# When a fused transformer and state-space kernel loads its weights, and in which order its scan turns and copies

## The chip, the cores and the metric

The kernel runs on all 8 cores of one Trainium2 chip. Each core works on one of the eight sequences, 4096 tokens of 1024 features, and runs the same program on it; the cores exchange nothing. The metric is the device time of the slowest core, in microseconds. The engines are named as in the profile: PE is the matmul engine (PEld its weight load), DVE the vector engine, ACT the scalar engine, POOL the GpSimd engine, SP the engine that here only issues DMAs. "PEclk" is the share of PE's full clock that was granted; its two levels are 1.2 and 2.4 GHz.

## What is computed

Two "macaron" layers, cut from the reference:

```python
x = x + 0.5 * ffn(layernorm(x))          # 1024 -> 4096 -> 1024, gelu, low-rank terms folded into the weights
x = x + attn(layernorm(x))               # one head of 1024, rotary, causal softmax, output projection
x = x + 0.5 * ffn(layernorm(x))
x = x + 0.5 * spectral(layernorm(x))     # fft, a complex matrix, inverse fft: one real 1024 x 1024 matrix M
x = x + mamba(layernorm(x))              # in-projection, conv of 16, scan over 8 heads of 256, gate, norm, out-projection,
                                         # t = y / sqrt(1 + y*y), t @ W_nl + b_nl + x
x = x + 0.5 * spectral(layernorm(x))
```

## The kernel before

The program is a row of phases. Between two phases stands `retire`, which clears the semaphores and makes all engines meet. Within a phase every engine has its own list of instructions, written out by hand, which it takes strictly in order; semaphores tie the lists together. So what an engine does late is late for everything behind it in its list.

- **First feed-forward (`Ffn0`, "f0a").** Eight blocks of 512 tokens. In a block PE multiplies with the first weights (line 554, 256 matmuls of 128x512), ACT applies gelu, then PE multiplies with the second weights (line 583). In the last block the first weights, the tile `f0a_w1` of 64 KB on each partition, are not read any more once line 554 is done. `Ffn0` has a hook, `late`, that POOL calls at that moment; the second feed-forward uses it to load the tables of the spectral phase, the first does not use it.
- **Projections (`phase_qkv`).** POOL first issues three DMAs that cast from f32 to bf16 on their way: `wv` and `wprojt` (2 MB each as bf16) into the tile that will hold the keys, `wqkt` (4 MB) into its own. PE turns the first four normalised tiles of tokens (line 346), then multiplies `wv` with `wprojt` (line 838, 128 matmuls; ACT copies the product, line 901), so that the attention yields the projected output at once; a bias follows (line 846), then q and k (line 864) and v (line 875) for eight blocks of 512 tokens. q and v go to memory, the keys stay.
- **Attention (`phase_softmax`).** 32 tiles of 128 queries; the first 16 take one pass over the keys, the others two. PE makes scores (line 1114), ACT the exponentials, PE turns them (line 1132) and multiplies with v (line 1148). V (8 MB) is loaded back by eight DMAs of 1 MB that POOL issues at the start. For each tile SP issues q (line 1084), x (line 1088) and the store of the result (line 1092). Beside this, POOL folds the spectral weights in eight steps (`weight_fold`, lines 1041 to 1052) at the tiles 10, 12, ... 24; SP issues 2 MB for each step, ahead of that tile's q and x.
- **Scan (`phase_ssd`).** 32 chunks of 128 tokens, in 38 iterations, since each chunk runs through a pipeline: iteration n scans chunk n, gates and turns chunk n-1, projects chunk n-2, applies W_nl to chunk n-3, normalises chunk n-4, and puts chunk n-6 through M. PE's order in iteration n is: `turn_bc(n+1)` (four small transposes, lines 2102 to 2105), `y(n,0)`, `y(n,1)` (lines 2144 and 2147), the turn of a normalised tile, `decay(n+1)` and `scores(n+1)` (lines 2113 and 2119), `spectral(n-6,0)` (line 2214), `y(n,2)`, `y(n,3)`, then turns, `out_proj`, `update`, `exponent`, `spectral(n-6,1)` and `nonlin(n-3)` (line 2202). DVE's order is: `copy_bc(n+1)` (lines 2388 to 2391, four small copies of what `turn_bc` left), `gated(n,0)`, `gated(n,1)` (line 2429), `make_gm` (line 2418), `make_ce` (line 2398), `last(n-6,0)` (line 2471), `gated(n,2)`, `gated(n,3)`, `make_bw` (line 2408), `grow`, `soft` (line 2448), `residual` (line 2463), `ln.stats` (lines 312 and 315). `decay` needs `copy_bc`, ACT's `exp_l` (line 2281) needs `decay`, `make_ce` needs `exp_l`. Two PSUM banks go round among `y`, `spectral`, `update` and `nonlin`; so `spectral(n-6,0)` waits until `gated(n,0)` has emptied its bank, and `y(n,3)` until `last(n-6,0)` has. POOL's list of an iteration ends and begins with `ln.root` (lines 322 to 327), which follows `ln.stats`, and `x_b` (line 2042), a sum of two tiles in SBUF.
- **The scan's weights.** The out-projection's 16 pieces of 512 KB go through five slots; SP issues a piece (line 1948) when ACT has scaled the one that held its slot (`wo_fold`, line 2377). ACT scales eight pieces at the end of iteration 0 and eight at the end of iteration 1. In SP's list the eight pieces stand ahead of the input `xs` of chunk n+2, and `turn_bc` of that chunk waits for it. W_nl and M are loaded by POOL in the phase's prologue.

Of the kernel before, what the change touches and what calls it, by code (L numbers as in the profile page):

```python
# [10 lines left out]
BF16 = mybir.dt.bfloat16  # L11
# [6 lines left out]
T = 4096  # L18
# [698 lines left out]
def phase_qkv(g, kt, src):  # L717
# [3 lines left out]
    wqk = g.S("qkv_wqk", [128, 8 * 2048], BF16)  # L721
    wv = g.S("qkv_wv", [128, 8 * 1024], BF16)
    wvn, wpj = kt[:, 0:8192], kt[:, 8192:16384]
# [11 lines left out]
    wload = [dma_sig(g, f"qkv_w_load{i}", 1) for i in range(3)]  # L735
# [14 lines left out]
    with nc.Block() as block:  # L750
        @block.gpsimd
        def _(h):
            h.dma_start(out=wvn.rearrange("p (k d) -> p k d", k=8),
                        in_=dr["wv"].rearrange("(k p) d -> p k d", p=128)).then_inc(*wload[0].inc)
            h.dma_start(out=wpj.rearrange("p (k d) -> p k d", k=8),
                        in_=dr["wprojt"].rearrange("(k p) d -> p k d", p=128)
                        ).then_inc(*wload[1].inc)
            h.dma_start(out=wqk[:, :].rearrange("p (k d) -> p k d", k=8),
                        in_=dr["wqkt"].rearrange("(k p) d -> p k d", p=128)
                        ).then_inc(*wload[2].inc)  # L760
# [66 lines left out]
        def _(h):  # L827
            for t in range(4):
                ln.turn(h, t, 6 + t % 2)
            h.wait_ge(*wload[0](0))  # L830
            h.wait_ge(*wload[1](0))
            for m in range(8):
                for half in range(2):
# [3 lines left out]
                    for k in range(8):  # L837
                        mm = h.matmul(ps[n % 4][:, :],
                                      wvn[:, k * 1024 + m * 128:k * 1024 + m * 128 + 128],
                                      wpj[:, k * 1024 + half * 512:k * 1024 + half * 512 + 512],  # L840
                                      start=(k == 0), stop=(k == 7))
# [8 lines left out]
            h.wait_ge(*wload[2](0))  # L850
# [33 lines left out]
        def _(h):  # L884
# [7 lines left out]
            for t in range(4):  # L892
                ln.normal(h, t)
                if t > 0:
                    copy(t - 1)
            copy(3)
            for m in range(8):
                for half in range(2):
                    n = m * 2 + half
                    h.wait_ge(*f_mm(m, half))  # L900
                    h.activation(out=wv[:, m * 1024 + half * 512:m * 1024 + half * 512 + 512],
                                 in_=ps[n % 4][:, :], func=AF.Identity).then_inc(*f_act.inc)
            for b in range(8):
# [55 lines left out]
def phase_softmax(g, kt, src, dst):  # L959
# [23 lines left out]
    v = g.S("sm_v", [128, 32 * 1024], BF16)  # L983
# [14 lines left out]
    fold_at = {10 + 2 * k: k for k in range(8)}  # L998
# [29 lines left out]
    with nc.Block() as block:  # L1028
        @block.gpsimd
        def _(h):  # L1030
# [24 lines left out]
            for i in range(8):  # L1055
# [10 lines left out]
        def _(h):  # L1066
            h.dma_start(out=fs[:, :], in_=dr["dft_sign"]).then_inc(*fs_in.inc)
            for t in range(NT + 2):
                if t - 1 in fold_at:
# [11 lines left out]
                if t < NT:  # L1081
                    if t >= 4:
                        h.wait_ge(*s_mm(of_unit[last_of[t - 4]][-1]))
                    h.dma_start(out=q[:, (t % 4) * 1024:(t % 4) * 1024 + 1024],
                                in_=dr["q_hbm"][t]).then_inc(*q_in[t % 4].inc)
                    if t >= 4:
                        h.wait_ge(*x_out[t % 4](t // 4 - 1))
                    h.dma_start(out=x_of(t), in_=src[t * 128:(t + 1) * 128, :]
                                ).then_inc(*x_in[t % 4].inc)
# [701 lines left out]
def phase_ssd(g, src, dst, lnrs, dtraw):  # L1791
# [127 lines left out]
    with nc.Block() as block:  # L1919
        @block.sync  # L1920
        def _(h):
# [12 lines left out]

            h.dma_start(out=ea, in_=dr["alog_bc"]).then_inc(*small[0].inc)
# [670 lines left out]
```

## Time and profile before

| | us |
|---|---|
| three runs | 4710.6, 4713.19, 5405.51 (median 4713.19) |
| the profiled execution | 4709.17, of which the slowest core's span 4707.6 |
| spans of the eight cores | 4683.4 to 4707.6, granted clock 0.962 to 0.967 |
| busy share of the span | PE 90%, PEld 45%, DVE 38%, ACT 32%, POOL 29% |
| DMA | mean 100 GB/s, share of 16 engines 27.0% for SP's queue, 3.8% for POOL's casting queue |

All rows and times are of core 4, the slowest; times within the span are counted from its first instruction. The highest of the three runs is set aside, as it was disturbed. In a line of the timeline the first number is the start, the second how long the group took, then engine, line of the kernel, operation, what was written and read, and the count; in brackets stand the idle time before it and what ended it.

### The profile page before, as it was taken

To read this page: it belongs to the slowest core of one execution; us is meant where nothing else is said; L and a number is where in the kernel's file an instruction comes from. 1 tells how busy PE (TensorE), PEld (TensorE's weight loads), DVE (VectorE), ACT (ScalarE), POOL (GpSimd) and SP (SyncE) were. 2 spreads that over 40 slices of the span, in tenths; PEclk is the share of its full clock that TensorE was granted. 3 is DMA by queue.
4 is the path that set the end of the run, shared out by engine and by line. 5 is a ranking of instruction groups with operands and counts; after the bars stand their busy time and mean duration, and the time that the engine had idled before them with its cause. 6 is when DMAs were issued, how large, how long until landed. Compare 5 with 4: busy or idle time off the path is not lost. (4 is left out here: it accounts for less than half of the span.)

```text
span 4707.6 us, 69091 instructions; the slowest of 8 cores (4683.4 to 4707.6 us)
## 1 busy us (share of the span) xinstructions
PE 4251.1 (90%) x24076; PEld 2112.2 (45%) x24076; DVE 1776.9 (38%) x3210; ACT 1498.3 (32%) x2289; POOL 1382.8 (29%) x1300
## 2 busy tenths in 40 slices
PE   6999999969996999799999999899899948888888
PEld 2444444424443444344444444444466624444444
DVE  5411111016553454471111100444145435666664
ACT  2222222112221222222222221444344445554544
POOL 1111111015543420002111111333000036777775
PEclk8999999979997999899999999999999959999999
DMA  7511111163327431282111113633212161222221
GB/s 226 181 54 59 59 54 54 41 121 119 114 95 241 170 109 47 79 280 96 54 63 66 56 45 113 154 128 124 98 50 55 55 190 63 90 82 84 84 82 59
DMA packets 168237, 470.35 MB, mean 100 GB/s; under 512 B 26176, under 2 KB 50752, under 8 KB 167264
## 3 DMA queue, kind: packets, MB, share of 16 engines
q1 hardware_dynamic: 149056, 430.01, 27.0%
q0 software_dynamic: 18848, 35.93, 3.8%
q8 instruction: 205, 3.36, 0.3%
q14 instruction: 128, 1.05, 0.1%
HBM read 342.76 MB, written 140.18 MB: 103 GB/s over the span
## 5 line engine op out<-in xcount | busy, mean ns | idle before, releaser
L554 PE MATMUL p<-sb_f0b_xlt,sb_mamba_xlt 128*128 128x512 bf16 x2048 | 451.3, 382 | 17.3 <-DVE sb_mamba_xlt L654 9.0
L554 PE MATMUL p<-sb_f0a_xlt,sb_f0a_w 128*128 128x512 bf16 x2048 | 450.3, 382 | 17.7 <-DVE sb_f0a_w L654 9.3
L583 PE MATMUL p<-sb_f0a_w,sb_f0a_ht 128*128 128x512 bf16 x1792 | 390.9, 379 | 2.5 <-DVE sb_f0a_xr L687 2.5
L583 PE MATMUL p<-sb_f0b_w,sb_f0b_ht 128*128 128x512 bf16 x1792 | 390.9, 379 | 0.5 <-DVE sb_f0b_xr L687 0.3
L609 ACT ACTIVATE sb_f0a_ht<-p,sb_f0a_b 128x512 bf16<-128x512 f32 x256 | 175.9, 687 | 523.2 <-PE p L554 523.2
L609 ACT ACTIVATE sb_f0b_ht<-p,sb_f0b_b 128x512 bf16<-128x512 f32 x256 | 175.9, 687 | 515.8 <-PE p L554 515.7
L554 PEld LDWEIGHTS p<-sb_f0b_xlt,sb_mamba_xlt 128*128 128x128 bf16 x2048 | 200.5, 98 | 264.0 <-issue 29.0
L554 PEld LDWEIGHTS p<-sb_f0a_xlt,sb_f0a_w 128*128 128x128 bf16 x2048 | 200.3, 98 | 263.6 <-issue 28.4
L1114 PE MATMUL p<-sb_kt,sb_sm_q 128*128 128x512 bf16 (+3 forms) x1152 | 247.7, 374 | 35.9 <-DMA sb_sm_q<-q_hbm 35.8
L583 PEld LDWEIGHTS p<-sb_f0a_w,sb_f0a_ht 128*128 128x128 bf16 x1792 | 174.2, 98 | 210.8 <-issue 3.4
L583 PEld LDWEIGHTS p<-sb_f0b_w,sb_f0b_ht 128*128 128x128 bf16 x1792 | 174.3, 98 | 208.4 <-issue 0.9
L1148 PE MATMUL p<-sb_sm_v,sb_sm_pt 128*128 128x512 bf16 x1056 | 247.7, 384 | 5.4 <-DVE sb_sm_pt L1209 5.4
L1400 PE MATMUL p<-sb_sp_wz,sb_mamba_xlt 128*128 128x512 bf16 x1024 | 233.7, 388 | 11.8 <-DVE sb_mamba_xlt L1512 11.8
L1638 PE MATMUL p<-sb_mamba_wx,sb_mamba_xlt 128*128 128x512 bf16 x1024 | 241.1, 379 | 0.1
L864 PE MATMUL p<-sb_qkv_xlt,sb_qkv_wqk 128*128 128x512 bf16 x1024 | 223.7, 379 | 13.6 <-ACT sb_qkv_xlt L887 9.9
L2180 PE MATMUL p<-sb_sd_wo,sb_sd_gt 128*128 128x512 bf16 x1024 | 234.8, 383 | 0.0
L953 DVE SCALAR_TENSOR_TENSOR sb_qkv_tmp<-p,sb_qkv_bqk,sb_qkv_cs 128x512 f32<-128x512 f32 x256 | 173.7, 744 | 133.0 <-PE p L864 132.4
L1174 ACT ACTIVATE sb_sm_p<-p,sb_sm_st 128x512 bf16<-128x512 f32 (+2 forms) x144 | 92.0, 648 | 381.2 <-DVE sb_sm_st L1202 381.2
L687 DVE SCALAR_TENSOR_TENSOR sb_f0a_xr<-p,sb_f0a_xr 128x512 f32<-128x512 f32 x64 | 43.2, 690 | 369.9 <-PE p L583 331.6
L687 DVE SCALAR_TENSOR_TENSOR sb_f0b_xr<-p,sb_f0b_xr 128x512 f32<-128x512 f32 x64 | 43.5, 690 | 368.8 <-PE p L583 328.1
L1114 PEld LDWEIGHTS p<-sb_kt,sb_sm_q 128*128 128x128 bf16 x1152 | 111.6, 101 | 156.4 <-issue 49.0
L1061 POOL TENSOR_TENSOR sb_sm_x<-sb_sm_x,sb_attn_b 128x1024 f32<-128x1024 f32 x32 | 75.1, 2346 | 335.7 <-DMA sb_sm_x<-xa_hbm 335.7
(280 smaller groups left out, 6730.2 us busy)
## 6 DMA issues: line engine op xcount, KB each, us to landing
sb_sd_xs<-xs_hbm SPq DMA_DIRECT2D x32, 560.0 KB, 4.3
sb_f0a_ln_xin<-x SPq DMA_DIRECT2D x32, 512.0 KB, 5.4
sb_f0a_xr<-x SPq DMA_DIRECT2D x32, 512.0 KB, 4.4
xa_hbm<-sb_f0a_xr SPq DMA_DIRECT2D x32, 512.0 KB, 2.7
sb_qkv_ln_xin<-xa_hbm SPq DMA_DIRECT2D x32, 512.0 KB, 4.6
sb_sm_x<-xa_hbm SPq DMA_DIRECT2D x32, 512.0 KB, 7.2
xb_hbm<-sb_sm_x SPq DMA_DIRECT2D x32, 512.0 KB, 3.0
sb_sm_fold_w<-dft_w SPq DMA_DIRECT2D x32, 512.0 KB, 6.3
```

Of the source, the lines that this page charges most:

```text
L554: mm = h.matmul(ps[n % 4][:, :], self.w1[:, k * 4096 + ht * 128:k * 4096 + ht * 128 + 128], xl[:, k * 512:(k + 1) * 512], start=(k == 0), ...
L583: mm = h.matmul(ps[4 + half][:, :], self.ht[:, k * 512 + i * 128:k * 512 + i * 128 + 128], self.w2[:, k * 1024 + half * 512:k * 1024 + hal ...
L609: h.activation(out=self.ht[:, ht * 512:(ht + 1) * 512], in_=ps[(b * 32 + ht) % 4][:, :], func=AF.Gelu, bias=self.b1[:, ht:ht + 1]).then_in ...
L687: h.scalar_tensor_tensor(xr[:, half * 512:half * 512 + 512], ps[self.o_bank(b, i, half)][:, :], 0.5, xr[:, half * 512:half * 512 + 512], o ...
L864: mm = h.matmul(ps[qk * 2 + part][:, :], wqk[:, k * 2048 + m * 128:k * 2048 + m * 128 + 128], xl[:, k * 512:(k + 1) * 512], start=(k == 0) ...
L953: h.scalar_tensor_tensor(tmp[qk * 4 + j][:, :], src_ps[:, :], bias, cs_, op0=ALU.add, op1=ALU.mult).then_inc(*rot.inc)
L1114: mm = h.matmul(ps[j][:, 0:w], q[:, (tq % 4) * 1024 + c * 128:(tq % 4) * 1024 + c * 128 + 128], kt[:, c * T + a * 128:c * T + e * 128], st ...
L1148: mm = h.matmul(ps[4 + half][:, :], pt[:, c0:c0 + 128], v[:, k * 1024 + half * 512:k * 1024 + half * 512 + 512], start=(k == units[u][1]), ...
L1174: h.activation(out=p[:, c0:c0 + w], in_=ps[j][:, 0:w], func=AF.Exp, bias=col(u, NM), accum_out=col(u, BS + j)).then_inc(*ex.inc)
L1400: mm = h.matmul(ps[2 + n % 3][:, :], xlv[:, k, b, r, :], wzv[:, k, q * 512:q * 512 + 512], start=(k == 0), stop=(k == 7))
L1638: mm = h.matmul(ps[n % 2][:, 0:w], xlv[:, k, b, r, :], wv[i][:, k, :], start=(k == 0), stop=(k == 7))
L2180: mm = h.matmul(ps[3 + 3 * j][:, :], gt[:, (n % 2) * 2048 + c * 128:(n % 2) * 2048 + c * 128 + 128], wo[:, c * 1024 + j * 512:c * 1024 + j ...
```

## The change

Five things are moved; the arithmetic stays as it was.

1. The first feed-forward gets the hook: POOL loads the three weights of the projections into the dead tile `low` (once `f0a_w1`) as soon as the last block's first matmuls are done; `wv` now comes in eight pieces of 128 columns. Afterwards V takes the same tile.
2. In `phase_qkv` the product of `wv` and `wprojt` comes first; the turns of the first four tiles stand between its later groups, and ACT's and DVE's lists follow that.
3. In `phase_softmax` V is loaded one piece after the other: two at the start, one at each of the tiles 2, 6, ... 22. The eight folds move from the tiles 10 to 24 to the tiles 15 to 29, and q and x stand ahead of the folds' DMAs in SP's list.
4. In the scan's prologue SP issues the pieces of the out-projection's weight earlier and `xs` of chunk 2 before the loop; ACT scales the pieces in twos and threes between its other work of iterations 0 and 1. POOL loads W_nl in iteration 0 and M in iteration 3.
5. In the scan's loop `turn_bc` and `copy_bc` of chunk n+2 stand late in iteration n (behind `spectral(n-6,1)` and `soft(n-2,1)`), and `decay(n+1)` and `scores(n+1)` open iteration n.

```diff
-def phase_qkv(g, kt, src):
+def load_projections(g, late):
+    wqk, wvs, wpj = late
+    def load(h, to):
+        for m in range(8):
+            h.dma_start(out=to[:, 16384 + m * 1024:17408 + m * 1024].rearrange(
+                            "p (k w) -> p k w", k=8),
+                        in_=g.dr["wv"].rearrange("(k p) d -> p k d", p=128)
+                        [:, :, m * 128:(m + 1) * 128]).then_inc(*wvs.inc)
+        h.dma_start(out=to[:, 24576:32768].rearrange("p (k d) -> p k d", k=8),
+                    in_=g.dr["wprojt"].rearrange("(k p) d -> p k d", p=128)).then_inc(*wpj.inc)
+        h.dma_start(out=to[:, 0:16384].rearrange("p (k d) -> p k d", k=8),
+                    in_=g.dr["wqkt"].rearrange("(k p) d -> p k d", p=128)).then_inc(*wqk.inc)
+    return load
...
-            for t in range(4):
-                ln.turn(h, t, 6 + t % 2)
-            h.wait_ge(*wload[0](0))
-            h.wait_ge(*wload[1](0))
+            h.wait_ge(*wload[1].all)
+            h.wait_ge(*wload[2](0))
             for m in range(8):
+                if m in (4, 5, 6, 7):
+                    ln.turn(h, m - 4, 6 + m % 2)
...
-    fold_at = {10 + 2 * k: k for k in range(8)}
+    fold_at = {15 + 2 * k: k for k in range(8)}
...
+            values(0)
+            values(1)
             for t in range(NT):
+                if t % 4 == 2 and t < 24:
+                    values(t // 4 + 2)
...
+            h.dma_start(out=nw, in_=dr["normw_pp"]).then_inc(*small[4].inc)
+            for w in range(3):
+                load_wo(w)
             load_sz(0)
             load_xs(1)
+            load_wo(3)
+            load_wo(4)
+            load_sz(1)
+            load_xs(2)
             for n in range(NI):
+                for w in (range(5, 13) if n == 0 else range(13, 16) if n == 1 else ()):
+                    load_wo(w)
...
+            turn_bc(1)
             for n in range(NI):
                 if nxt:
-                    turn_bc(n + 1)
+                    decay(n + 1)
+                    scores(n + 1)
                 if n < NC:
                     y(n, 0)
                     y(n, 1)
                 if xt:
                     turn_round(("xt", n - 5, 0))
                     ln.turn(h, n - 5, 2, 1)
-                if nxt:
-                    decay(n + 1)
-                    scores(n + 1)
...
                     spectral(n - 6, 1)
+                if n + 2 < NC:
+                    turn_bc(n + 2)
                 if nl:
                     nonlin(n - 3, 0)
                     nonlin(n - 3, 1)
...
+                if n == 0:
+                    folds(5, 6)
+                if n == 1:
+                    folds(13, 14)
...
                     state(n + 1, 0)
                     state(n + 1, 1)
+                if n == 0:
+                    folds(7, 8)
+                if n == 1:
+                    folds(15)
...
                     exp_e(n + 1)
+                if n == 0:
+                    folds(9, 10)
...
+                if n == 0:
+                    folds(11, 12)
...
-                if nxt:
-                    copy_bc(n + 1)
                 if n < NC:
                     gated(n, 0)
                     gated(n, 1)
...
                     soft(n - 2, 1)
+                if n + 2 < NC:
+                    copy_bc(n + 2)
                 if nl:
                     residual(n - 3, 0)
                     residual(n - 3, 1)
```

## Rows read from the trace of the kernel before

**Rows 1.** Timeline of PE, end of the feed-forward to the first q and k.
```profile
910.66 55.42 PE L583 MATMUL p<-sb_f0a_w,sb_f0a_ht 128*128 128x512 bf16 x256
...
1014.04 29.99 PE L838 MATMUL p<-sb_kt 128*128 128x512 bf16 x128 [8.29 <-DMA sb_kt<-wprojt]
...
1048.53 13.76 PE L864 MATMUL p<-sb_qkv_xlt,sb_qkv_wqk 128*128 128x512 bf16 x63 [1.05 <-DVE sb_attn_b L934]
```
**Rows 2.** Busy time of each engine by stretch; last granted clock, DMA share, GB/s.
```profile
1408.00:1465.00 57.00, 26.56 (x105) 12.04 (x105) 13.98 (x43) 5.48 (x14) 19.05 (x14) 0.65 0.88 282
...
3786.00:3886.00 100.00, 31.04 (x149) 16.52 (x150) 32.46 (x68) 39.94 (x54) 40.41 (x33) 0.50 0.69 213
```
**Rows 3.** PE's waits, 1412 to 1700: us in total, times, longest us.
```profile
PE p L1114 <- DMA sb_sm_q<-q_hbm: 35.8, 9, 8.8
...
PE p L1148 <- DVE sb_sm_pt L1209: 4.7, 3, 4.3
```
**Rows 4.** Timeline of PE, the scan's iterations 1 and 2.
```profile
3846.80 0.28 PE L2102 MATMUL p<-sb_idb,sb_sd_xs 128*64 128x128 bf16 x1 [14.19 <-DMA sb_sd_xs<-xs_hbm]
...
3876.64 0.29 PE L2102 MATMUL p<-sb_idb,sb_sd_xs 128*64 128x128 bf16 x1 [16.87 <-DMA sb_sd_xs<-xs_hbm]
...
3885.73 0.37 PE L2144 MATMUL p<-sb_sd_xs,sb_sd_m 128*128 128x256 bf16 x1 [8.26 <-POOL sb_sd_m L1990]
```
**Rows 5.** Waits of SP's list, 3786 to 3880: us in total, times, longest us.
```profile
SPq L1947 <- ACT sb_sd_wo L2377: 61.8, 9, 37.8
```
**Rows 6.** PE's waits in the scan, 3960 to 4640.
```profile
PE p L2144 <- DVE sb_sd_x L2471: 45.6, 26, 2.2
PE p L2113 <- DVE sb_sd_ls L2391: 30.0, 25, 1.5
```
**Rows 7.** Timeline of PE, the first matmul of `y(n,3)` in two neighbouring iterations.
```profile
4298.10 0.27 PE L2144 MATMUL p<-sb_sd_xs,sb_sd_m 128*128 128x256 bf16 x1 [1.90 <-DVE sb_sd_x L2471]
...
4323.88 0.27 PE L2144 MATMUL p<-sb_sd_xs,sb_sd_m 128*128 128x256 bf16 x1 [1.89 <-DVE sb_sd_x L2471]
```
**Rows 8.** Timeline of POOL, the feed-forward's last block and the next phase's start.
```profile
932.47 2.34 POOL L448 TENSOR_TENSOR sb_f0a_xr<-sb_f0a_xr,sb_f0a_erow 128x1024 f32<-128x1024 f32 x1 [66.65 <-DMA sb_f0a_xr<-x]
...
971.07 1.12 POOL L753 DMA_DIRECT2D sb_kt<-wv  x1 [22.48 <-POOLq L157]
```
**Rows 9.** DMA issues of POOL: count, KB each, median us to landing.
```profile
sb_qkv_wqk<-wqkt POOLq DMA_DIRECT2D x1, 4096.0 KB, 65.1
...
sb_kt<-wv POOLq DMA_DIRECT2D x1, 2048.0 KB, 23.1
sb_kt<-wprojt POOLq DMA_DIRECT2D x1, 2048.0 KB, 41.7
...
sb_mamba_wbc<-w_in POOLq DMA_DIRECT2D x1, 256.0 KB, 15.5
```
**Rows 10.** Timeline of ACT, scaling of the out-projection's weight.
```profile
3835.81 5.29 ACT L2377 ACTIVATE sb_sd_wo<-sb_sd_x,sb_sd_small 128x1024 bf16<-128x1024 f32 x5
```
**Rows 11.** Timeline of DVE in the second iteration of group 7.
```profile
4317.87 0.21 DVE L315 BATCH_NORM_AGGREGATE sb_sd_ln_mv<-sb_sd_ln_st 128x2 f32<-128x12 f32 x1
...
4318.64 1.27 DVE L2429 TENSOR_TENSOR sb_sd_g<-p,sb_sd_sz 128x512 bf16<-128x512 f32 x2
4319.84 0.28 DVE L2418 TENSOR_TENSOR sb_sd_gm<-p,sb_sd_tri 128x128 f32<-128x128 f32 x1
4321.04 1.98 DVE L2398 TENSOR_TENSOR sb_sd_ce<-sb_sd_el,sb_sd_ct 128x1024 bf16<-128x1024 f32 x1 [0.92 <-ACT sb_sd_el L2281]
4322.95 0.68 DVE L2471 SCALAR_TENSOR_TENSOR sb_sd_x<-p,sb_sd_x 128x512 f32<-128x512 f32 x1
```
**Rows 12.** Timeline of DVE, `make_ce` of an early iteration (no sum on POOL beside it).
```profile
3935.39 1.23 DVE L2398 TENSOR_TENSOR sb_sd_ce<-sb_sd_el,sb_sd_ct 128x1024 bf16<-128x1024 f32 x1 [0.86 <-ACT sb_sd_el L2281]
```
**Rows 13.** Timeline of POOL in the iteration of group 11: `x_b`.
```profile
4319.60 2.35 POOL L2042 TENSOR_TENSOR sb_sd_x<-sb_sd_x,sb_sd_hb 128x1024 f32<-128x1024 f32 x1
```
**Rows 14.** DVE's waits in the scan, 3985 to 4640.
```profile
DVE sb_sd_t L2448 <- ACT sb_sd_o L2318: 111.8, 50, 3.0
```

More of the change, by code:

```diff
@@ L752, in _ @@
         def _(h):
[L753 to L760, printed above, removed]
             for t in range(4):
@@ L1053, in weight_fold, with values @@
                                 op=ALU.subtract).then_inc(*fold.inc)
-            for i in range(8):
+            def values(i):
                 h.dma_start(out=v[:, i * 4096:(i + 1) * 4096].rearrange("p (t d) -> p t d", t=4),
@@ L1068, in _ @@
             for t in range(NT + 2):
+                if t < NT:
+                    if t >= 4:
+                        h.wait_ge(*s_mm(of_unit[last_of[t - 4]][-1]))
+                    h.dma_start(out=q[:, (t % 4) * 1024:(t % 4) * 1024 + 1024],
+                                in_=dr["q_hbm"][t]).then_inc(*q_in[t % 4].inc)
+                    if t >= 4:
+                        h.wait_ge(*x_out[t % 4](t // 4 - 1))
+                    h.dma_start(out=x_of(t), in_=src[t * 128:(t + 1) * 128, :]
+                                ).then_inc(*x_in[t % 4].inc)
                 if t - 1 in fold_at:
@@ L1933, in load_sz, with load_wo @@
                             ).then_inc(*sz_in[n % 2].inc)
+            def load_wo(w):
+                if w >= NX:
+                    h.wait_ge(*wo_fold(w - NX))
+                h.dma_start(out=x_of(w), in_=dr["w_out"][w * 128:(w + 1) * 128, :]
+                            ).then_inc(*wo_in[w % NX].inc)
             h.dma_start(out=ea, in_=dr["alog_bc"]).then_inc(*small[0].inc)
@@ L2318, in soft, with fold, folds @@
                 h.activation(out=o, in_=o, func=AF.Exp, scale=-0.5).then_inc(*o_act.inc)
+            def fold(w):
+                h.wait_ge(*wo_in[w % NX](w // NX))
+                h.activation(out=wo[:, w * 1024:(w + 1) * 1024], in_=x_of(w),
+                             func=AF.Identity, scale=nw[:, w:w + 1]).then_inc(*wo_fold.inc)
+            def folds(*ws):
+                for w in ws:
+                    fold(w)
             h.wait_ge(*small[0](0))
@@ L2329, in _ @@
             h.activation(out=et[:, :], in_=ps[1][:, 0:256], func=AF.Exp).then_inc(*pro_a.inc)
+            h.wait_ge(*small[4](0))
+            folds(0, 1, 2)
             h.wait_ge(*pro_v(15))
@@ L2337, in _ @@
             exp_e(0)
-            h.wait_ge(*small[4](0))
+            folds(3, 4)
             for n in range(NI):
@@ L2373, in _ @@
                     ln.normal(h, n - 4)
-                if n < 2:
-                    for w in range(n * 8, n * 8 + 8):
-                        h.wait_ge(*wo_in[w % NX](w // NX))
-                        h.activation(out=wo[:, w * 1024:(w + 1) * 1024], in_=x_of(w),
-                                     func=AF.Identity, scale=nw[:, w:w + 1]).then_inc(*wo_fold.inc)
+                if n == 0:
+                    folds(11, 12)
         @block.vector
@@ L2511, in _ @@
             make_gm(0)
+            copy_bc(1)
             h.wait_ge(*pro_a(5))
@@ L2558, in build_program @@
         x0, xa, xb = g.dr["x0"], g.dr["xa_hbm"], g.dr["xb_hbm"]
+        wload = [g.keep(dma_sig(g, f"projection_load{i}", n)) for i, n in enumerate((1, 8, 1))]
         with g.room():
-            Ffn0(g, "f0a", x0, xa, g.S("f0a_w1", [128, 8 * 4096], BF16)).run()
-            g.retire()
-        with g.room():
+            low = g.S("low", [128, 8 * T], BF16)
+            with g.room():
+                Ffn0(g, "f0a", x0, xa, low, load_projections(g, wload)).run()
+                g.retire()
             kt = g.S("kt", [128, 8 * T], BF16)
@@ L2566, in build_program @@
             with g.room():
-                phase_qkv(g, kt, xa)
+                wload = [g.last_use(w) for w in wload]
+                phase_qkv(g, kt, low, wload, xa)
                 g.retire()
             with g.room():
-                phase_softmax(g, kt, xa, xb)
+                phase_softmax(g, kt, low, xa, xb)
                 g.retire()
```

56 lines of the change are left out of this document (19 added, 37 removed).

## The prediction

> **What bounds the kernel now.** I read the engines' busy shares first: PE works 90% of the span, so most of the time is matmuls, which the change leaves as they are. What can be won is PE's idle time, and I looked for it where the change acts: busy time by stretch, then PE's waits in each stretch, then the timeline of the engines around the longest. The reader is to see four places. At the start of the projections PE has nothing to multiply until `wprojt` has landed [rows 1]. In the attention's start the DMA share is 0.88 while PE is busy 26.56 of 57 us [rows 2], and the tiles wait for q [rows 3]. In the scan's prologue PE is busy a third of the time at a granted clock of 0.50, the lower level [rows 2], waiting for `xs`, whose issue stands in SP's list behind weights that wait for ACT [rows 4, 5]. In the scan proper `y(n,3)` waits 1.9 us in each iteration for `last(n-6,0)` on DVE [rows 6, 7].
>
> The sum is made against the profiled execution, 4709.2 us; the median of the runs is 4.0 higher, and 4 is added at the end. Two per cent, about what a measurement of this kernel can tell from no change, is 94 us, so "faster" means below 4619.
>
> **1. Projections: -37.** The feed-forward's last matmul ends at 910.66 + 55.42 = 966.08, POOL issues `wv` at 971.07 [rows 1, 8], and `wprojt` lands 41.7 us after its own issue [rows 9], so PE's fold begins at 1014.04 and q and k at 1048.53. The hook opens when the last block's first matmuls are done, 910.66. All three loads took 65.1 us [rows 9]: from 911 they end near 976; `wv` and `wprojt` end near 911 + 41.7 = 953. The fold can then start when the phase does, 5 us behind the last matmul as POOL did, at 971 to 972, with 18 us in hand. It takes 29.99 [rows 1], the bias product and the turns, which lay in the wait before and now stand between the groups, some 6; the turns wait for ACT's normalising between its copies, 1 to 2. q and k then start near 1011 instead of 1048.5, which is -37. What hides the loads is 55 us of matmuls that read nothing from memory that is late; the ten issues (about 1 us each by `wv`'s 1.12) stand on POOL ahead of one bias sum, that of tile 30, at 932.47 [rows 8], which its own input sets and not the issues, over at about 921. DVE wants that sum when the fifth of eight equal parts of the 55.42 us ends, 945.3, so 10 us remain if `x` comes late beside 8 MB of weights. The store of the last tile shares the DMA with the end of `wqkt`: 1 to 3 us. Bounds -40 and -28.
>
> The pieces of `wv` are the unknown. From below they cost what one piece did, 23.1; from above I take the one casting load of this narrow shape, 256 KB in 15.5 us [rows 9]; eight in a row are 124. That one stood alone, so most of it is a start that eight in a queue share; I take 23 and keep the other end as a rival. The Trainium skill, "DMA: Bandwidth & Descriptors", section "Specifications", speaks against the pieces: a transfer under 512 bytes does a read-modify-write in the DMA engine, and a piece writes 256 bytes at a time. No row here separates that. If the eight took twice the 23.1, an estimate by that rule, PE would start 4 us later, -33 in place of -37.
>
> **2. Attention: -27.** q's waits are 35.8 us in 9, the longest 8.8 being the phase's own start [rows 3], which stays: 27.0 left. They come from 8 MB of V that is queued at once and from the folds' 2 MB, issued ahead of q in SP's list. With two pieces of V at the start and q ahead of the folds' DMAs, both go. A piece of V is asked for at tile 4i-6 and needed at tile 4i, so several tiles lie between; POOL issues it ahead of that tile's bias sum, 1 us, and that tile's own output comes later. SP now waits for q's slot before it loads a fold's weights, which are wanted a tile later. The folds' sums on POOL and DVE stalled PE once for 4.3 us [rows 3]; that may only move to another tile. Bounds -36 and -18.
>
> **3. Scan's prologue: -29.** The waits 14.19, 16.87 and 8.26 [rows 4] are 39.3; SP stood 61.8 us behind ACT's scaling [rows 5]. Now `xs` of chunk 2 is issued before the loop and W_nl and M leave the first rush, so these waits go. What is late next is ACT: of its 16 scalings those that stand ahead of `exp_l`, `exp_e` and `state` lie on the path, 7 to 15, I take 10, at 5.29 / 5 = 1.06 us [rows 10], 10.6. That leaves -28.7. Bounds -15 and -39.
>
> **4. Iterations 3 to 5: -4.** There PE waits 1.2 us for `copy_bc` before `decay` (30.0 in 25) [rows 6]; this wait goes since the copies are an iteration old. Three by 1.2 is 3.6.
>
> **5. Steady scan: -37.** The period is 4323.88 - 4298.10 = 25.78 us [rows 7], and its chain goes `last(n-6,0)`, `y(n,3)`, ACT's long row, `soft`, `residual`, `ln.stats`, then the next `gated` and `make_ce`. Let A be the end of `ln.stats`, 4318.08 [rows 11]. Today: copies to A + 0.56, `gated` to A + 1.76, `make_gm`, 0.92 of waiting for `exp_l`, `make_ce` from A + 2.96 for 1.98, `last` at A + 4.87, `y(n,3)` at A + 5.80. After: A comes 0.53 later, since `copy_bc` now stands ahead of `residual`; `gated` starts at A + 0.03, `make_gm` at A + 1.23, and `make_ce` at about A + 1.43, as `decay` stands at the head of PE's list and `exp_l` is long done. `make_ce` then takes 1.23, as it does where POOL has no sum beside it [rows 12], and `last` starts at A + 2.6, where `spectral(n-6,0)`, 1.9 us from the moment at which `gated(n,0)` is over, is due too. `y(n,3)` follows 0.93 after `last` has begun, as today [rows 7, 11]: A + 3.6 or 3.8. Against today that is 5.80 - 3.7 - 0.53 = 1.5 us an iteration. Of the 26 waits [rows 6] 25 repeat: -37. PE itself stays free: `decay` and `scores` fill the place of the transposes that leave the head of its list. POOL's later sums get 1.5 us less before `low` and have, by their own waits, more than that. Bounds +13 (first rival) and -45.
>
> Sum: -37 - 27 - 29 - 4 - 37 = -134; 4709.2 - 134 = 4575, and with 4 for the median 4579; I say 4580.
>
> **The rivals.** (a) *POOL's sum goes first.* Today `make_ce` took 1.98 beside POOL's `x_b`, which ran from 4319.60 to 4321.95 [rows 11, 13], and ended 1.07 after it; without that neighbour it took 1.23 [rows 12]. Two sums that read two tiles in SBUF evidently don't run at once on DVE and POOL. After the change `make_ce` comes at A + 1.43 and `x_b` at A + 1.52: who is first decides, by 0.09 us. If POOL is, `make_ce` ends where it did, A + 4.94, and every iteration carries the 0.53 alone: 25 x 0.53 = +13 in place of -37, 4630. The Trainium skill, "SBUF — State Buffer", section "Who interferes with whom", states it as an exclusive lock: whoever issues first holds the pair of ports for the whole instruction, the other blocks fully. By that rule the trace agrees (1.98 against 1.23). The 0.09 us is the difference of two chains that I shifted; it speaks for DVE, weakly.
>
> (b) *The pieces of `wv` are slow.* At 15.5 each, 124 us, `wv` lands at 1035 and `wprojt` 18.6 (41.7 - 23.1) later, 1054: PE starts 82 us later than in my sum, 4662. Against it: one long load of the same bytes took 23.1.
>
> (c) *The folds land on worse tiles.* From tile 16 each tile makes two passes, and what DVE does at its end is on the path of the next. If each of eight folds brings today's one stall of 4.3, +34: 4614.
>
> (d) *Slower.* `decay(n+1)` now heads PE's list, so everything PE does in an iteration waits for `copy_bc`, which stands behind `soft(n-2,1)` and so behind ACT. Each us that the copies come late is 29 us in all; from 134 / 29 = 4.6 us late it is slower than before. The longest two waits of `soft` for ACT, 3.0 each [rows 14], one after the other, would be 6: 4580 + 174 = 4754. Against it: `copy_bc(n+1)` is made in iteration n-1, before `residual` and `ln.stats`, and `decay(n+1)` comes behind `nonlin(n-3)`, 3.6 us of matmuls that are queued ahead of it.
>
> (e) That an edit does nothing: if V's slow landing was not the cause of q's waits, they stay, +27, 4607.
>
> **How the numbers follow.** Forecast 0.54, (a) 0.24, (b) 0.06, (c) 0.07, (d) 0.03, (e) 0.06. The forecast's own bounds come from the terms: the attention's other 9, the iteration's other 8 and the prologue's 10 do not all fall together, so some 30 below, 4550; above, the prologue's 14 and the projections' 9 make some 25, 4605. With (a), (c) and (e) the range is 4550 to 4645, which leaves out (b), (d) and the ends. Faster by over 2%: the forecast, (e) and most of (c), and of (a) what comes with better terms elsewhere: 0.69. Slower: 0.02. Same: 0.29.
>
> **What would show it.** In the profile after: three casting loads that issue near 911, PE's fold at about 972 and q and k near 1011; no wait of the scores for q of over 1 us after the first; no wait of the scan's transposes for `xs`, and scalings of ACT in twos ahead of `exp_l`; in the scan a period near 24.3 us and `make_ce` of 1.23 that starts before `x_b`. A `make_ce` of near 3.5 behind an `x_b` that began first shows (a); a fold of PE later than 980 with a wait for `wprojt`, (b); waits of line 1148 for DVE in the tiles from 16 on, (c); a wait of `decay` for the copies, (d). I am wrong if the iteration's chain closes elsewhere than on `last(n-6,0)`: then the 37 us of part 5 are not there.

## The result

The changed kernel takes 4592.83 us (median of 4 runs, 4591.21 to 4600.18) against 4711.9 in the same series for the kernel before: a ratio of 0.9753, 95% interval 0.9733 to 0.9772. Faster, and inside the range; the forecast was 4580. Many executions of the later runs were disturbed, on one die or both, so the verdicts below go by stretches of the profile on undisturbed cores, and by a ratio where enough undisturbed runs stood behind one; where four cores alone are named, the other four were disturbed.

A stretch here goes from the first or last start of one line's matmuls on PE to that of another's, each core by itself; the table has the median of the eight cores of the profiled executions.

| stretch | before | after | difference | forecast |
|---|---|---|---|---|
| first block to the feed-forward's last matmul | 949.5 | 950.4 | +0.9 | |
| from there to the first q and k | 82.2 | 54.1 | -28.1 | -37 |
| first scores to the attention's last matmul | 543.7 | 517.0 | -26.7 | -27 |
| first `y` to the first `spectral` (iterations 0 to 6) | 159.5 | 133.2 | -26.3 | -33 |
| first `spectral` to the last `y` (steady scan) | 651.6 | 619.6 | -32.0 | -37 |
| the nine others together | 2290.9 | 2293.0 | +2.1 | |

(The last row sums medians.) The four stretches of the change hold -113.1 of the -134 that was forecast. The profiled execution of after, 4600.18, is 7 us above its median and that of before, 4709.17, 3 below, so the profiles show some 10 us less of a gain than the medians do.

The rows of after, on core 4 as before. PE's timeline from the feed-forward to the first q and k answers to [rows 1]:

```profile
906.93 55.42 PE L583 MATMUL p<-sb_f0a_w,sb_f0a_ht 128*128 128x512 bf16 x251
975.71 2.72 PE L845 MATMUL p<-sb_low 128*128 128x512 bf16 x6 [13.37 <-PEq L157]
...
1012.94 13.97 PE L871 MATMUL p<-sb_qkv_xlt,sb_low 128*128 128x512 bf16 x63 [1.08 <-DVE sb_attn_b L941]
```

The fold no longer waits for a load but for the phase itself: 13.4 us of meeting at the barrier (`PEq`), where I had put 5; on the eight cores it is 13.4 to 18.4. POOL's timeline and the DMA issues of 900 to 985 (count, KB each, median us to landing) answer to [rows 8, 9]:

```profile
907.73 7.25 POOL L724 DMA_DIRECT2D sb_low<-wv  x8 [46.99 <-PE p L554]
914.91 0.93 POOL L728 DMA_DIRECT2D sb_low<-wprojt  x1
```

```profile
sb_low<-wqkt POOLq DMA_DIRECT2D x1, 4096.0 KB, 58.2
sb_low<-wv POOLq DMA_DIRECT2D x8, 256.0 KB, 8.2
sb_low<-wprojt POOLq DMA_DIRECT2D x1, 2048.0 KB, 29.8
xa_hbm<-sb_f0a_xr SPq DMA_DIRECT2D x4, 512.0 KB, 9.6
```

The lines of the kernel before that they are held against are, from the same two views:

```profile
972.18 0.89 POOL L755 DMA_DIRECT2D sb_kt<-wprojt  x1
```

```profile
xa_hbm<-sb_f0a_xr SPq DMA_DIRECT2D x4, 512.0 KB, 2.6
```

`wv` and `wprojt` are in at 914.91 + 29.8 = 944.7, 37.0 us after the first issue; before it was 972.18 + 41.7 - 971.07 = 42.8. So no cost of the pieces is to be seen, though the two did not run beside the same traffic. The feed-forward's stores, a median of 2.6 us before, take 9.6.

PE's waits in the attention (1365 to 1940) and in the scan's prologue (3715 to 3850) and steady part (3850 to 4510), us in total, times, longest us, answer to [rows 3, 4, 6]:

```profile
PE p L1125 <- DMA sb_sm_q<-q_hbm: 14.3, 5, 6.8
```

```profile
PE p L2165 <- POOL sb_sd_m L2007: 12.9, 3, 4.6
PE p L2134 <- DVE sb_sd_ls L2431: 10.5, 5, 6.2
...
PE p L2235 <- ACT sb_sd_xl L2384: 34.9, 23, 1.7
PE p L2165 <- DVE sb_sd_x L2511: 17.6, 26, 2.1
```

q's waits behind the first are 7.5 us on this core, from 27.0; in the median of the eight cores they are 9.7, from 25.6. The attention gained from something else too. PE's busy time on core 5, where the trace has all 2768 matmuls in both, by stretch, before and after (length, PE, PEld, DVE, ACT, POOL; last the granted clock, DMA share, GB/s):

```profile
1413.50:1957.40 543.90, 506.06 (x2768) 248.80 (x2768) 249.71 (x622) 120.18 (x337) 141.69 (x71) 0.96 0.36 126
```

```profile
1383.10:1902.10 519.00, 497.59 (x2768) 246.03 (x2768) 248.94 (x622) 119.83 (x337) 142.91 (x72) 0.98 0.38 132
```

The same matmuls took 8.5 us less, at a granted clock of 0.98 instead of 0.96; on the four cores whose records are complete in both it is 7 to 13 us.

No transpose of the scan waits for `xs` any more. `decay` (line 2134) waits for `copy_bc` more than before, once 6.2 us, and POOL's m is still waited for. Before (3786 to 3960) these two were

```profile
PE p L2144 <- POOL sb_sd_m L1990: 18.5, 3, 8.3
...
PE p L2113 <- DVE sb_sd_ls L2391: 4.0, 3, 1.7
```

In the steady part `y(n,3)` waits 0.6 us for `last`, and `spectral(n-6,0)` waits for ACT's copy of the turned tile, a wait that stood there only once before (1.4 us). One iteration, by its timeline (the engine stands in the third place), answers to [rows 7, 11, 13]:

```profile
4180.56 0.27 PE L2165 MATMUL p<-sb_sd_xs,sb_sd_m 128*128 128x256 bf16 x1 [0.62 <-DVE sb_sd_x L2511]
...
4198.50 0.62 PE L2134 MATMUL p<-sb_sd_lt,sb_sd_hot 24*128 24x128 bf16 x8
...
4200.91 0.21 DVE L315 BATCH_NORM_AGGREGATE sb_sd_ln_mv<-sb_sd_ln_st 128x2 f32<-128x12 f32 x1
...
4202.16 1.89 PE L2235 MATMUL p<-sb_sd_wm,sb_sd_xl 128*128 128x512 bf16 x8 [1.37 <-ACT sb_sd_xl L2384]
...
4202.62 1.22 DVE L2438 TENSOR_TENSOR sb_sd_ce<-sb_sd_el,sb_sd_ct 128x1024 bf16<-128x1024 f32 x1
4202.65 3.40 POOL L2063 TENSOR_TENSOR sb_sd_x<-sb_sd_x,sb_sd_hb 128x1024 f32<-128x1024 f32 x1
...
4204.17 0.69 DVE L2511 SCALAR_TENSOR_TENSOR sb_sd_x<-p,sb_sd_x 128x512 f32<-128x512 f32 x1 [0.33 <-PE p L2235]
...
4205.11 0.27 PE L2165 MATMUL p<-sb_sd_xs,sb_sd_m 128*128 128x256 bf16 x1 [0.62 <-DVE sb_sd_x L2511]
```

The period is 4205.11 - 4180.56 = 24.55 instead of 25.78. `make_ce` begins 0.03 us ahead of `x_b`, takes 1.22, and now it is `x_b` that is stretched, from 2.35 to 3.40.

### The profile page after: what moved, and what is told of

Same layout as the page of the kernel before. It is cut to its first block and busy times, and to the rows that moved or that the text cites. A ratio compares the mean times of both kernels' runs of the same rounds, so it can differ in the third digit from the quotient of the medians.

```text
span 4598.6 us, 69091 instructions; the slowest of 8 cores (4573.5 to 4598.6 us)
## 1 busy us (share of the span) xinstructions
PE 4236.6 (92%) x24076; PEld 2103.3 (46%) x24076; DVE 1762.0 (38%) x3210; ACT 1500.2 (33%) x2289; POOL 1385.4 (30%) x1307
## 2 busy tenths in 40 slices
DMA packets 175517, 470.35 MB, mean 102 GB/s; under 512 B 34480, under 2 KB 59056, under 8 KB 174544
## 5 line engine op out<-in xcount | busy, mean ns | idle before, releaser
L554 PE MATMUL p<-sb_f0a_xlt,sb_low 128*128 128x512 bf16 x2048 | 450.6, 382 | 20.0 <-DVE sb_low L654 11.4
L554 PEld LDWEIGHTS p<-sb_f0a_xlt,sb_low 128*128 128x128 bf16 x2048 | 200.4, 98 | 266.3 <-issue 31.6
L1159 PE MATMUL p<-sb_low,sb_sm_pt 128*128 128x512 bf16 x1056 | 245.1, 381 | 3.2 <-DVE sb_sm_pt L1220 3.2
L871 PE MATMUL p<-sb_qkv_xlt,sb_low 128*128 128x512 bf16 x1024 | 223.7, 379 | 13.6 <-ACT sb_qkv_xlt L894 9.9
L312 DVE BATCH_NORM_STATS2 sb_f0a_ln_st<-sb_f0a_ln_xin 128x6 f32<-128x512 f32 x64 | 41.0, 683 | 347.4 <-DMA sb_f0a_ln_xin<-x 347.4
L2235 PE MATMUL p<-sb_sd_wm,sb_sd_xl 128*128 128x512 bf16 x512 | 122.3, 383 | 56.0 <-ACT sb_sd_xl L2384 32.0
```

Of the source, the lines that this page charges most:

```text
L554: mm = h.matmul(ps[n % 4][:, :], self.w1[:, k * 4096 + ht * 128:k * 4096 + ht * 128 + 128], xl[:, k * 512:(k + 1) * 512], start=(k == 0), ...
L871: mm = h.matmul(ps[qk * 2 + part][:, :], wqk[:, k * 2048 + m * 128:k * 2048 + m * 128 + 128], xl[:, k * 512:(k + 1) * 512], start=(k == 0) ...
L1159: mm = h.matmul(ps[4 + half][:, :], pt[:, c0:c0 + 128], v[:, k * 1024 + half * 512:k * 1024 + half * 512 + 512], start=(k == units[u][1]), ...
L2235: mm = h.matmul(p[:, :], xl[:, c0:c0 + 128], wm[:, c * 1024 + half * 512:c * 1024 + half * 512 + 512], start=(c == 0), stop=(c == 7))
```

## The experiments

All edits are to the changed kernel. Each time in the text is a stretch of the table above.

**1. Who is first, DVE or POOL (e1_pool_first).** A second small product ahead of `make_gm`, into a tile that nobody reads:

```diff
+    gm2 = g.S("sd_gm2", [128, 128])
...
                 h.wait_ge(*g_mm(n))
+                h.tensor_tensor(gm2[:, :], ps[7][:, 0:128], tri[:, :], op=ALU.mult)
                 h.tensor_tensor(gm[:, :], ps[7][:, 0:128], tri[:, :],
```

> The changed kernel with one more small product on DVE ahead of make_gm, 0.28 us long, into a tile that nobody reads, so that make_ce comes some 0.2 us later and POOL's x_b, which followed make_ce by 0.03 us, is first. Theory (who issues first holds the port): make_ce waits for the end of x_b, A + 1.5 + 2.4, and ends about 2.0 us later than now in nearly every iteration; the period goes from 24.55 to about 26.5, the kernel to about 4592 + 26 x 2.0 = 4643. Rival (the neighbour only slows make_ce a little, or last is late for another reason): at most the 0.2 of the added product, 26 x 0.2 = 5, so 4592 to 4598.

The steady part took 681.8 instead of 619.6, +62.2; the ratio to the kernel before is 0.9888 (0.984 to 0.9937), so about half of the change's gain is gone. In the timeline of core 3 POOL is first by 0.17 us, and `make_ce` ends 4207.93 - 4206.86 = 1.07 us behind it, as it did before the change (4323.02 - 4321.95):

```profile
4204.51 2.35 POOL L2064 TENSOR_TENSOR sb_sd_x<-sb_sd_x,sb_sd_hb 128x1024 f32<-128x1024 f32 x1
4204.68 3.25 DVE L2439 TENSOR_TENSOR sb_sd_ce<-sb_sd_el,sb_sd_ct 128x1024 bf16<-128x1024 f32 x1
4207.86 0.68 DVE L2513 SCALAR_TENSOR_TENSOR sb_sd_x<-p,sb_sd_x 128x512 f32<-128x512 f32 x1
```

The loss is more than the 52 that I expected: the iterations take 26.4 and 28.0 us, most of them by turns. The timeline of core 3 shows a second meeting of the same kind in the long ones. POOL's next sum (line 2073) begins ahead of the second half of `make_bw` (line 2449), whose two halves then take 3.44 us together. In the short iteration that follows, the second half begins first, the two take 1.28, and POOL's sum is the one that is stretched:

```profile
4210.50 3.44 DVE L2449 TENSOR_TENSOR sb_sd_bw<-sb_sd_xs,sb_sd_w 128x512 bf16<-128x512 bf16 x2
4210.81 2.57 POOL L2073 TENSOR_TENSOR sb_sd_x<-sb_sd_x,sb_sd_bnl 128x1024 f32<-128x1024 f32 x1
...
4238.13 1.28 DVE L2449 TENSOR_TENSOR sb_sd_bw<-sb_sd_xs,sb_sd_w 128x512 bf16<-128x512 bf16 x2
4238.85 2.77 POOL L2073 TENSOR_TENSOR sb_sd_x<-sb_sd_x,sb_sd_bnl 128x1024 f32<-128x1024 f32 x1
```

Of 25 iterations on each core 12 or 13 are long (over 27.2 us); 10 or 11 of these have this, and none of the short ones. No run tests it by itself.

**2. The same with POOL held back (e9_pool_waits).** The added product stays; `x_b` waits for `make_ce`:

```diff
                 if 0 <= k < NC:
+                    if n + 1 < NC:
+                        h.wait_ge(*ce_done(n + 1))
                     h.wait_ge(*ln.normed(k))
```

> The run in which POOL's x_b went first, with its added product on DVE, and with one wait more: x_b waits for make_ce. Theory (the order of issue alone decides): make_ce takes 1.2 us again although it starts 0.2 later, the period goes back from 26.4 to about 24.6 and the steady part from 681.8 to 620 to 625. Rival (the added product, or DVE's later start by itself, made the 62 us): the steady part stays near 680.

618.3 on cores 4 to 7: the whole 62 us are back, with the added product still in place. `make_ce` takes 1.21 again, and POOL's sum 2.34 behind it (timeline of core 5):

```profile
4182.99 1.21 DVE L2441 TENSOR_TENSOR sb_sd_ce<-sb_sd_el,sb_sd_ct 128x1024 bf16<-128x1024 f32 x1
4184.41 2.34 POOL L2066 TENSOR_TENSOR sb_sd_x<-sb_sd_x,sb_sd_hb 128x1024 f32<-128x1024 f32 x1 [1.55 <-DVE sb_sd_ce L2441]
```

So the order of issue decided the 62 us. That issue order decides which of the two blocks is what the Trainium skill, "SBUF — State Buffer", section "Who interferes with whom", states; the trace agrees, 1.21 against 3.25 us for the same instruction.

**3. The chain of the iteration (e2_turn_early, e3_copy_early, e4_both).** In the first the turn of a normalised tile stands ahead of `y(n,0)`:

```diff
                     scores(n + 1)
+                if xt:
+                    turn_round(("xt", n - 5, 0))
+                    ln.turn(h, n - 5, 2, 1)
                 if n < NC:
                     y(n, 0)
                     y(n, 1)
-                if xt:
-                    turn_round(("xt", n - 5, 0))
-                    ln.turn(h, n - 5, 2, 1)
```

> The changed kernel with the turn of the normalised tile n-5 ahead of y(n,0) on PE instead of behind y(n,1). In the changed kernel PE waits 1.4 us in an iteration for ACT's copy of that turn before spectral(n-6,0). Theory (spectral waits for the later of two chains, this copy and gated(n,0), which ends only some 0.2 us before it): the wait passes to gated(n,0), gain 0.15 x 25 = 4 us, 4589. Rival (the copy alone sets it): the copy comes 0.6 us earlier, gain 15 us, 4577.

In the second `copy_bc` stands ahead of DVE's wait for ACT:

```diff
+                if n + 2 < NC:
+                    copy_bc(n + 2)
                 if o:
                     soft(n - 2, 1)
-                if n + 2 < NC:
-                    copy_bc(n + 2)
```

> The changed kernel with copy_bc(n+2) ahead of soft(n-2,1) on DVE instead of behind it; DVE idles there 1.5 us for ACT, so ln.stats ends 0.5 us earlier. Theory (spectral waits for ACT's copy of the turn): nothing in the steady part; in the iterations while the pipeline fills decay no longer waits for the copies, up to 6 us; 4587 to 4593. Rival (the DVE chain through ln.stats still closes the iteration): 0.53 x 25 = 13 us, 4579.

The third has both.

> Both edits of the two runs before together. Theory (two chains meet at spectral(n-6,0), so both must be shorter): spectral begins 0.65 us earlier, 25 x 0.65 = 16 us and the filling's few us, 4573, more than the two gains alone added. Rival (the gains add, or there is a third chain, ACT's): the sum of the two, or less than 5 us.

The steady part took 619.7, 620.3 and, on cores 4 to 7, 619.2: nothing, alone or together, and my 16 us for both were wrong. (Ratios 0.9776, 0.9723 to 0.983, for the first; 0.9778, 0.9719 to 0.9837, for both.) The waits tell why. In the first, PE's wait of `spectral` changed its releaser from ACT's copy to `gated` and kept its size (1.5 us an iteration); with both (core 7) it is

```profile
PE p L2235 <- DVE sb_sd_g L2469: 35.6, 24, 1.8
```

and on DVE `residual(n-3,1)` waits for PE, which the timeline of that run shows:

```profile
4095.79 0.75 DVE L2503 SCALAR_TENSOR_TENSOR sb_sd_x<-p,sb_mamba_rs,sb_sd_x 128x512 f32<-128x512 f32 x1 [0.48 <-PE p L2223]
```

So there is a third chain, which neither edit touches: the end of `nonlin(n-3)` on PE, `residual`, `ln.stats`, `gated(n,0)`, `spectral(n-6,0)`, `last`, `y(n,3)`. The copies ahead of `soft` were worth something in the filling iterations, 129.2 instead of 133.2 (131.2 with both edits), where `decay` had waited for them: its waits there fell from 10.5 to 5.3 us.

**4. A shorter chain (e8_shorter_loop).** `ln.stats` leaves that chain:

```diff
                     residual(n - 3, 1)
-                    ln.stats(h, n - 3)
+                    if n + 1 >= NC:
+                        ln.stats(h, n - 3)
...
                     make_bw(n + 1)
+                if 0 <= n - 4 < NC - 4:
+                    ln.stats(h, n - 4)
...
-                if 0 <= n - 4 < NC:
+                if n >= NC and n - 4 < NC:
                     ln.root(h, n - 4)
...
                     h.tensor_tensor(x_of(k), x_of(k), bnl[:, :], op=ALU.add).then_inc(*x_pre.inc)
+                if 0 <= n - 4 < NC - 4:
+                    ln.root(h, n - 4)
```

The last part moves POOL's `ln.root` behind `x_pre`. With it come POOL's wait of e9; the turn first in PE's iteration and ACT's copy of it ahead of `exp_l`; the early copies; and the halves of `wqkt` of e5 (below).

> A version after the first four runs. The run with both edits showed a third chain: nonlin's last matmul, residual, ln.stats, gated(n,0), spectral(n-6,0). Here ln.stats of tile n-4 stands behind make_bw, where DVE idles 1.6 us, POOL's x_b waits for make_ce and ln.root stands behind x_pre; the turn stands first in PE's iteration, ACT's copy of it ahead of exp_l, copy_bc ahead of soft(n-2,1), and wqkt comes in halves. Theory (these chains meet at spectral(n-6,0), and none other is as long): spectral begins about 1.5 us earlier, the period falls from 24.55 to about 23.1, the steady part from 619.6 to 583; with 8 us of the projections and 4 of the filling 4545. Rival (POOL's list, of which 18.6 us of 23 are busy, becomes the bound through make_m): the period stays at 24 to 24.6 and PE waits for POOL's m at y(n,0); 4570 to 4585.

The ratio to the kernel before is 0.9697 (0.9673 to 0.972), 4565.49 us in the median: it beats the changed kernel. The steady part took 595.7, -23.9; the projections 48.0, -6.1; the filling 128.9, -4.3. I had expected 583. The rival is out: POOL idles 2.7 us for `make_ce` in an iteration, and PE never waits for m. What is late next stands in the waits and the timeline of DVE on core 4:

```profile
PE p L2246 <- DVE sb_sd_g L2480: 18.1, 24, 1.0
...
4166.52 1.29 DVE L2480 TENSOR_TENSOR sb_sd_g<-p,sb_sd_sz 128x512 bf16<-128x512 f32 x2 [0.95 <-PE p L2179]
```

`gated(n,0)` now waits for `y(n,0)`, which stands behind the turn, `decay` and `scores`.

**5. The late start of the projections (e5_qk_halves).** Only the q half of `wqkt` comes from the hook; POOL loads the k half first thing in `phase_qkv`:

```diff
-        h.dma_start(out=to[:, 0:16384].rearrange("p (k d) -> p k d", k=8),
-                    in_=g.dr["wqkt"].rearrange("(k p) d -> p k d", p=128)).then_inc(*wqk.inc)
+        load_qk(g, h, to, wqk, 0)
...
+            load_qk(g, h, low, wload[0], 1)
             for t in range(4):
                 ln.root(h, t)
...
```

> The changed kernel with only the q half of wqkt (2 MB) loaded from the hook, behind wv and wprojt; POOL loads the k half when the projections' phase begins. Theory (the phase begins late because the feed-forward's last store, which took 9.7 us instead of 2.7, shares the DMA queues with wqkt): the last store lands in about 3 to 5 us, the gap from the feed-forward's last matmul to the fold's first goes from 13 to 18 us back to 6 or so, the stretch from there to the first q and k from 54.1 (median of the cores) to 45 to 47, the kernel about 8 us faster, 4585. Rival (x of the last tiles is late, or the fold waits for wprojt): the gap stays, 4593; or the k half is late at the first k, up to 10 us slower.

The stretch to the first q and k took 47.8 (cores 0 to 3) instead of 54.1, and the fold begins on core 2

```profile
967.38 2.72 PE L852 MATMUL p<-sb_low 128*128 128x512 bf16 x6 [4.79 <-PEq L157]
```

so the gap of 13 to 18 us is the 5 of the prediction again. The waits of SP's list from 900 to 985 on the same core say where it was, first in the changed kernel and then in this one:

```profile
SPq L518 <- DMA xa_hbm<-sb_f0a_xr: 9.2, 1, 9.2
SPq L695 <- PEq L695: 5.5, 1, 5.5
```

```profile
SPq L518 <- DMA xa_hbm<-sb_f0a_xr: 2.2, 1, 2.2
...
SPq L695 <- PEq L695: 0.2, 1, 0.2
```

SP's wait for the feed-forward's last store falls from 9.2 to 2.2, and its wait for PE at the end of that phase from 5.5 to 0.2 (2.2 and 0.2 on core 4 before the change, too). The ratio is 0.9756 (0.9714 to 0.9798), no difference from the changed kernel that these runs can tell. So the traffic of `wqkt` beside the last store made the phase late, and half of it moved away is enough. Only half of what the barrier gave back arrives, though: the gap is 12.4 us shorter in the median of the eight cores (4.8 from 17.2), and the time from the fold to the first q and k 6.3 longer (43.1 from 36.8). In it PE waits for ACT before the turns of the first tiles (PE's waits of e5 on core 3, 965 to 1020):

```profile
PE p L346 <- ACT sb_qkv_xlt L901: 5.5, 1, 5.5
```

The changed kernel had about half a us of this on core 4. No run says whether the k half or the earlier start of the fold makes this wait. Why PE itself reached the end of the phase late in the changed kernel, by 2.3 us on core 4 and 5.5 on core 2, with its matmuls long done, the profile doesn't show.

**6. The attention's three edits (e6_v_at_once, e7_q_behind_folds, e10_folds_early, e11_folds_early_q_behind).** V's eight pieces at once:

```diff
-            values(0)
-            values(1)
+            for i in range(8):
+                values(i)
             for t in range(NT):
-                if t % 4 == 2 and t < 24:
-                    values(t // 4 + 2)
```

> The changed kernel with all eight pieces of V issued at the attention's start, as before the change, the rest as changed. Theory (V's queue made q late in the first tiles): q's waits behind the first go from 7.5 us back to about 16, the attention's stretch from 517.0 (median of the cores) to about 526 to 530, the kernel 4602 to 4606. Rival (the folds' loads ahead of q were the whole of it): 517, no change.

q and x behind the folds' loads, as SP's list was before:

```diff
             for t in range(NT + 2):
-                if t < NT:
...
-                    h.dma_start(out=q[:, (t % 4) * 1024:(t % 4) * 1024 + 1024],
-                                in_=dr["q_hbm"][t]).then_inc(*q_in[t % 4].inc)
...
                 if t + 1 in fold_at:
...
+                if t < NT:
...
+                    h.dma_start(out=q[:, (t % 4) * 1024:(t % 4) * 1024 + 1024],
+                                in_=dr["q_hbm"][t]).then_inc(*q_in[t % 4].inc)
```

> The changed kernel with q and x behind the folds' four loads in SP's list again, V by pieces as changed. Theory (2 MB of a fold's weights ahead of q make the tile wait): waits of 4 to 5 us for q at some of the eight tiles, 10 to 25 us in all, the attention 527 to 540. Rival (later tiles take two passes, so q has time): no waits at all, 517, and the move of the folds to the tiles 15 to 29 was enough alone.

The folds back at their tiles:

```diff
-    fold_at = {15 + 2 * k: k for k in range(8)}
+    fold_at = {10 + 2 * k: k for k in range(8)}
```

> The changed kernel with the folds back at the tiles 10, 12, ... 24, q and x ahead of the folds' loads and V by pieces as changed. Theory A (the place of the folds matters, because the earlier tiles are short): the attention goes from 517.0 (median of the cores) to 522 to 527, with the 4.3 us stall of line 1148 at the fifth fold. Theory B (V's queue and q behind the folds were all): 517.

Both of these:

> The changed kernel with both: folds back at the tiles 10 to 24 and q behind their loads; of the attention's edits only V by pieces is left. Theory A (q waits behind the folds' 2 MB at short tiles, and did not at the long ones): waits for q of 4 to 5 us at two or three tiles as before the change, 10.6 in all, attention 530 to 535. Theory B (V by pieces also thins the queue for the folds): 517 to 522.

| attention, median of the cores | us |
|---|---|
| before the change | 543.7 |
| V by pieces alone (e11) | 534.9 |
| and q ahead of the folds' loads (e10) | 522.5 |
| and the folds at tiles 15 to 29 (after) | 517.0 |
| as after, but V at once (e6) | 527.6 |
| as after, but q behind the loads (e7) | 517.5 |

The cores of one run lie up to 18 us apart (e10: 515.8 to 533.5; after: 514.1 to 521.0).

V at once costs 10.6, as forecast; q's waits on core 4 go from 14.3 to

```profile
PE p L1123 <- DMA sb_sm_q<-q_hbm: 22.7, 6, 6.8
```

q behind the loads costs 12.4 when the folds are early and nothing in the median when they are late, though three of the eight cores then take 522.4 to 525.7. With early folds, behind the loads, the old stall is there as well; PE's waits of e11 on core 4:

```profile
PE p L1125 <- DMA sb_sm_q<-q_hbm: 28.7, 9, 8.3
...
PE p L1159 <- DVE sb_sm_pt L1220: 6.3, 4, 4.7
```

The two edits for q are thus two ways to the same end: a tile from 15 on, of two passes for the most part, is long enough for 2 MB and q.

**7. W_nl and M in the prologue again (e12_weights_in_rush).** Both loads go back to POOL's prologue:

```diff
+            h.dma_start(out=wn[:, :].rearrange("p (k d) -> p k d", k=8),
+                        in_=dr["w_nl"].rearrange("(k p) d -> p k d", p=128)).then_inc(*wn_in.inc)
...
             for n in range(NI):
-                if n == 0:
-                    h.dma_start(out=wn[:, :].rearrange("p (k d) -> p k d", k=8),
...
```

> The changed kernel with W_nl and M loaded in the scan's prologue again, the rest as changed. Theory (SP's order, xs of chunk 2 ahead of the weights that wait for ACT, brought most of the prologue's gain): the stretch from the first y to the first spectral goes from 133.2 (median of the cores) to 135 to 140. Rival (the 4 MB in the prologue's queue were what made xs, and POOL's hb, late): 145 to 160.

139.3 instead of 133.2: +6.1 of the 26.3 gained. The other 20 are left for the rest of the change in this stretch, the order in SP's and ACT's lists above all; these were not run apart.

## Why the prediction was right

**Projections (-37; measured -28.1).** The mechanism was right: no piece of it waits for a load. The term that was mis-sized is the store that "shares the DMA with the end of `wqkt`: 1 to 3 us". The gap was 13.4 on core 4 and 18.2 on core 1 instead of 5, and e5, which takes 2 MB out of the queue, brings it back to 4.8. A second term was too small in e5: the turns' wait for ACT, put at "1 to 2", was 5.5 on its core 3. Of the rivals, (b) is out: 8 pieces and `wprojt` landed 37 us after the first issue. Its price came from a load that I took to have stood alone; two loads of 1 MB were issued 1.0 and 1.9 us behind it (POOL's timeline of before, 2952.6). The rule on transfers under 512 bytes (the Trainium skill, "DMA: Bandwidth & Descriptors", "Specifications") is not seen in the time: the page of the profile counts 34480 packets under 512 bytes instead of 26176, and the loads were no later.

**Attention (-27; -26.7).** Right in sum by luck. The forecast was q's waits alone, 27.0, "both go". They fell by 16 in the median of the cores, and four or more waits, the longest 4.7 us, stayed on each, where the sign was "no wait ... of over 1 us". Another 7 to 13 us came from the matmuls themselves, at a granted clock of 0.98 instead of 0.96, which the sum did not have. V's part was right by e6. Rival (c), worse tiles for the folds, was wrong in sign: the later tiles are worth 5.5 us on top in the median (e10). That q's order ahead of the loads brings a gain of its own was wrong as well; with the late folds it brings nothing (e7).

**Prologue and filling (-33; -26.3).** The waits for `xs` went, as said. Of the three waits that part 3 struck out the third, 8.26, is one for POOL's m and not for `xs`, as its row says; m cost 18.5 us before and still costs 12.9. The mis-sized step is part 4, "this wait goes since the copies are an iteration old". They are not: `copy_bc(n+2)` is made in iteration n and `decay(n+2)` opens iteration n+1. While no `nonlin` is queued ahead of it on PE, `decay` does wait, 10.5 us in 5 times, up to 6.2. That is the mechanism of rival (d), at the place where its cover was missing, and the run with earlier copies takes 4.0 us of it away. The slower side was right in kind and far from its point: in the steady part `decay` waits 2.2 us in all.

**Steady scan (-37; -32.0).** The step on the port was right and decided the result: `make_ce` first, by 0.03 us instead of 0.09, and 1.22 us long. That it fell on this side was luck in part, as a miss of 0.06 in a margin of 0.09 says. Rival (a) was real, and dearer than I priced it, by the second meeting in e1's long iterations for one. I put it at 13 us above the kernel before in this part; with the added product the steady part is 681.8, which is 30 above. The step that failed is the end of the iteration, "`last` starts at A + 2.6, where `spectral(n-6,0)` ... is due too". `last` starts at 4204.17, 3.05 after A, since `spectral` begins later, and the gain is 25.78 - 24.55 = 1.23 an iteration instead of 1.5. I had `spectral` wait for `gated(n,0)` alone. It waits for ACT's copy and for `gated`, which end together, and ahead of `gated` stands `nonlin`'s end: e2, e3 and e4 shortened what comes before the first two without any gain, and e8, which among other edits takes `ln.stats` out of the third chain, gains 23.9.

What stays open: why PE reached that barrier late beside `wqkt`; and which of its five edits to the loop e8 needs, since they were not run one by one.

## What to carry to other kernels

Where two engines share a port, look at which instruction issues first, and by how much: here 0.03 us of luck held 62 us, and one semaphore wait on the engine with time to spare makes it certain. A load that is moved under the tail of a phase can slow that phase's last stores, and the barrier waits for them, here 13 to 18 us; move as much as the next phase's first work needs. When an edit takes a wait away and nothing gets faster, read what the same engine now waits for: three chains of nearly one length met at one instruction, and the gain came only with a version that shortened the third as well.

## What the hardware showed that I had not expected

A margin of 0.03 us in issue order was stable: on each of the eight cores `make_ce` was first in all iterations that have both but one, where `x_b` was first by 0.33 us and `make_ce` took 3.1; its median was 1.22. The instruction that comes second looks held and not slowed: POOL's sum ended 2.21 us behind the end of `make_ce` and DVE's product in e1 1.07 behind the end of the sum, each 0.14 or 0.15 less than it takes by itself (2.35 and 1.22). And stores of 512 KB beside 8 MB of casting loads took 9.6 us instead of 2.6.
